# One attention and expert layer on one core: value projection for four heads at a time, bias columns copied by VectorE, another order of steps

## What was changed

The value projection multiplies a block of 128 tokens by the weights of two pairs (256 columns) and is done every second step's worth at a time, half of it in each step, in two parts (`va`, `vb`). The bias columns of two token blocks are packed side by side, so that four transposes fill one bank (`aug`) where eight filled two, and VectorE alone copies the rows out, in four pieces of 32x512. The causal maxima are written back to PSUM, not to a bf16 tile in SBUF. Several steps are put at other chunk numbers.

```diff
-PERIOD = [("aug0", 1), ("aug1", 1), ("q0", 2), ("q1", 2), ("sum1", -1), ("mx", 0), ("v0", 1), ("pr0", -1), ("pr1", -1),
-          ("nk0", 2), ("nk1", 2), ("mgu", 0), ("nq0", 2), ("nq1", 2), ("gate", 2), ("v1", 1), ("mrow", 1), ("meo", 0),
-          ("sum0", 0), ("k0", 3), ("k1", 3)]
+PERIOD = [("aug", 1), ("sum1", -1), ("q0", 2), ("q1", 2), ("mx", 0), ("pr0", -1), ("pr1", -1), ("va", 0), ("nk0", 2),
+          ("nk1", 2), ("mgu", 0), ("nq0", 2), ("nq1", 2), ("gate", 2), ("vb", 0), ("mrow", 1), ("sum0", 0), ("meo", 0),
+          ("k0", 3), ("k1", 3)]
...
+            def load_wv(m):
+
+                if 2 * m < NPAIR:
+                    wait(sp, S["wv_hi_ready"], m)
+                    wait(sp, S["wv_lo_ready"], m)
+                    for k in range(2):
+                        sp.dma_start(vraw[:, k * P:(k + 1) * P], w3[pair(2 * m + k), :, 2 * P:3 * P]
+                                     ).then_inc(S["wv_in"], 16)
...
-                load_wv(s + 2)
+                if s % 2 == 1:
+                    load_wv((s + 3) // 2)
...
-                o = spare(f"v{c}", p)
-                for j in range(4):
-                    at = batch(p) * T + c * CH + j * P
-                    last = mm3(o[:, j * P:(j + 1) * P], xh[:, at:at + P], xl[:, at:at + P], vh[:, :], vl[:, :])
+                o = spare(("va", "vb")[h], s)
+                for j in range(2):
+                    at = batch(2 * m) * T + (4 * (s % 2) + 2 * h + j) * P
+                    last = mm3(o[:, 2 * j * P:2 * (j + 1) * P], xh[:, at:at + P], xl[:, at:at + P], vh[:, :], vl[:, :])
                 last.then_inc(S["spare_ready"], 1)
...
-            def bias_rows(p):
-
-                pe.wait_ge(S["bias_ready"], p + 1)
-                for c in range(2):
-                    o = spare(f"aug{c}", p)
-                    for j in range(4):
-                        last = nc.tensor.transpose(o[:, j * P:(j + 1) * P], R[:, 4 * c + j, :], ident)
-                    last.then_inc(S["spare_ready"], 1)
+            def bias_rows(p):
+
+                pe.wait_ge(S["bias_ready"], p + 1)
+                o = spare("aug", p)
+                for j in range(TB // 2):
+                    last = nc.tensor.transpose(o[:, j * P:(j + 1) * P], R[:, j, :], ident)
+                last.then_inc(S["spare_ready"], 1)
...
+                    if i == 1 and s > 0:
+                        row_sums(s - 1, 1)
                     if i == 1 and prep:
                         project(s + 2, 0)
-                    if i == 2 and s > 0:
-                        row_sums(s - 1, 1)
                     if i == 2:
                         moe_step(s, i)
-                    if i == 3 and nxt:
-                        values(s + 1, 0)
-                    if i == 4 and s > 0:
+                    if i == 3 and s > 0:
                         project_out(s - 1)
-                    if i == 5 and prep:
+                    if i == 4 and prep:
+                        values(s, 0)
                         head_norm(s + 2, 1)
-                    if i == 6:
+                    if i == 5:
                         moe_step(s, i)
-                    if i == 7 and prep:
+                    if i == 6 and prep:
                         head_norm(s + 2, 0)
-                    if i == 8 and prep:
-                        gate(s + 2)
                     if len(maxima) == 4:
                         max_chunk(s + 1, maxima[3])
+                    if i == 7 and prep:
+                        gate(s + 2, range(TB))
+                    if i == 8 and prep:
+                        values(s, 1)
                     if i == 9 and nxt:
-                        values(s + 1, 1)
-                    if i == 10 and nxt:
                         max_row(s + 1)
+                    if i == 9:
+                        row_sums(s, 0)
                     if i == 10:
                         moe_step(s, i)
-                        row_sums(s, 0)
...
-                    if i == 0 and nxt:
-                        take_bias(s + 1)
...
-                o, free = taken("aug1", p)
+                o, free = taken("aug", p)
                 for a in range(2):
-                    v.tensor_copy(KM[p % 2][AUG:AUG + 32, a, CH:T], o[AUG + 32 * a:AUG + 32 * a + 32, :]
-                                  ).then_inc(S["bias_rows_1"], 1)
+                    rows_of = KM[p % 2][AUG:AUG + 32, a, :].rearrange("r (j e q) -> r e j q", e=2, q=P)
+                    for e in range(2):
+                        v.tensor_copy(rows_of[:, e, :, :], o[D * e + 32 * a:D * e + 32 * a + 32, :].rearrange(
+                            "r (j q) -> r j q", q=P)).then_inc(S["bias_rows"], 1)
...
-                    v.tensor_tensor_reduce(biased[:, g % 2, 0:w], SM[:, g % 2, 0:w], causal[:, CH - w:CH], 1.0, NEG,
+                    v.tensor_tensor_reduce(SM[:, g % 2, 0:w], SM[:, g % 2, 0:w], causal[:, CH - w:CH], 1.0, NEG,
                                            ALU.add, ALU.max, o).then_inc(S["max_taken"], 1)
```

More of the change, by code:

```diff
@@ L70 @@
           8: range(20, 24)}
-PREP = ["k0", "k1", "q0", "q1", "nk0", "nk1", "nq0", "nq1", "gate"]
-PERIOD = [("aug0", 1), ("aug1", 1), ("q0", 2), ("q1", 2), ("sum1", -1), ("mx", 0), ("v0", 1), ("pr0", -1), ("pr1", -1),
-          ("nk0", 2), ("nk1", 2), ("mgu", 0), ("nq0", 2), ("nq1", 2), ("gate", 2), ("v1", 1), ("mrow", 1), ("meo", 0),
-          ("sum0", 0), ("k0", 3), ("k1", 3)]
-ORDER = [(_n, 0) for _n in PREP + ["aug0", "aug1"]] + [(_n, 1) for _n in PREP[:-1]]
-ORDER += [("mrow", 0), ("v0", 0), ("v1", 0), ("gate", 1), ("k0", 2), ("k1", 2)]
+PREP = ["k0", "k1", "q0", "q1", "nk0", "nk1", "nq0", "nq1"]
+PERIOD = [("aug", 1), ("sum1", -1), ("q0", 2), ("q1", 2), ("mx", 0), ("pr0", -1), ("pr1", -1), ("va", 0), ("nk0", 2),
+          ("nk1", 2), ("mgu", 0), ("nq0", 2), ("nq1", 2), ("gate", 2), ("vb", 0), ("mrow", 1), ("sum0", 0), ("meo", 0),
+          ("k0", 3), ("k1", 3)]
+USES = {"va": NPAIR - 2, "vb": NPAIR - 2}
+ORDER = [(_n, 0) for _n in PREP + ["gate", "aug"]] + [(_n, 1) for _n in PREP]
+ORDER += [("mrow", 0), ("gate", 1), ("va", -2), ("vb", -2), ("va", -1), ("vb", -1), ("k0", 2), ("k1", 2)]
 for _s in range(NPAIR):
-    ORDER += [(_n, _s + _d) for _n, _d in PERIOD if 0 <= _s + _d < NPAIR]
+    ORDER += [(_n, _s + _d) for _n, _d in PERIOD if 0 <= _s + _d < USES.get(_n, NPAIR)]
 ORDER += [("sum1", NPAIR - 1), ("pr0", NPAIR - 1), ("pr1", NPAIR - 1)] + [("ft", _g) for _g in range(4)]
@@ L137, in layer @@
         acc = ACC[:, 0:N]
-        R = ACC[:, 3 * T:4 * T].rearrange("p (j r) -> p j r", r=P)
+        RT = sb("bias_columns", [P, TB * 64])
+        R = RT[:, :].rearrange("p (j r) -> p j r", r=P)
+        R4 = RT[:, :].rearrange("p (t a r) -> p t a r", a=2, r=32)
         xh, xl = sb("xn_hi", [P, N], r32), sb("xn_lo", [P, N], r32)
@@ L143, in layer @@
         wh, wl = sb("w_hi", [P, 2 * P], r32), sb("w_lo", [P, 2 * P], r32)
-        vraw = sb("wv_raw", [P, P])
-        vh, vl = sb("wv_hi", [P, P], r32), sb("wv_lo", [P, P], r32)
+        vraw = sb("wv_raw", [P, 2 * P])
+        vh, vl = sb("wv_hi", [P, 2 * P], r32), sb("wv_lo", [P, 2 * P], r32)
         RAW = sb("qk", [P, 2, T])
@@ L154, in layer @@
         QX, KX = ([XX[i][:, k, :, :] for i in range(2)] for k in range(2))
-        V = [sb(f"v{i}", [P, TB, 2, D]) for i in range(2)]
+        V = [m.rearrange("p (k t a d) -> p k t a d", k=2, a=2, d=D)
+             for m in (sb("values", [P, 2 * T])[:, :], ACC[:, 2 * T:4 * T])]
         ones_col = sb("ones_columns", [P, D])
@@ L162, in layer @@
         causal = sb("causal_of_max", [P, CH])
-        biased = sb("causal_scores", [P, 2, CH], bf16)
         mrow = sb("minus_max_row", [2 * TB, P], r32)
@@ L230, in layer @@
             "v_ready", "u2_ready", "gate_abs", "gate_exp", "gate_ln", "gs", "causal_ready",
-            "bias_ready", "bias_rows_0", "bias_rows_1",
+            "bias_ready", "bias_rows",
             "max_scores", "max_taken", "max_ready", "mrow_ready", "mrow_in", "scores", "probs_ready",
@@ L383, in project, with values @@
                     mm3(o, wh[:, w], wl[:, w], xh[:, tokens], xl[:, tokens]).then_inc(S["spare_ready"], 1)
[L385 to L389, removed]
-                o = spare(f"v{c}", p)
-                for j in range(4):
-                    at = batch(p) * T + c * CH + j * P
-                    last = mm3(o[:, j * P:(j + 1) * P], xh[:, at:at + P], xl[:, at:at + P], vh[:, :], vl[:, :])
+            def values(s, h):
+                m = s // 2 + 1
+                if s % 2 == 0 and h == 0:
+                    pe.wait_ge(S["wv_hi_ready"], m + 1)
+                    pe.wait_ge(S["wv_lo_ready"], m + 1)
+                o = spare(("va", "vb")[h], s)
+                for j in range(2):
+                    at = batch(2 * m) * T + (4 * (s % 2) + 2 * h + j) * P
+                    last = mm3(o[:, 2 * j * P:2 * (j + 1) * P], xh[:, at:at + P], xl[:, at:at + P], vh[:, :], vl[:, :])
                 last.then_inc(S["spare_ready"], 1)
@@ L401, in head_norm, with gate @@
```

(125 more changed lines are left out.)

## The computation

```python
x  = L0_attn_x                       # (2, 1024, 128), float32
xn = layernorm(x)
# attention, 16 heads of 64
q, k, v = (xn @ Wq), (xn @ Wk), (xn @ Wv)            # per head (1024, 64)
q, k = rmsnorm(q, q_rms_w), rmsnorm(k, k_rms_w)
gate = softplus(einsum('bthd,hd->bht', k, u / norm(u)) / 8)
bias = -max(i - j, 0) * softplus(omega) * slopes * gate[j]    # causal
y    = softmax(q @ k.T / 8 + bias) @ v
attn = y @ Wproj
# experts: 32, top 8 of a token, 128 slots each
gu   = einsum('ech,efh->ecf', buf, gate_up_proj)
ffn  = scatter(einsum('ecf,ehf->ech', silu(gate) * up, down_proj) * weight)
out  = x + attn + ffn
```

## Where the time went without the edit

| | us |
|---|---|
| median of 3 runs | 846.06 |
| profiled execution: its time / its span | 849.96 / 847.9 |
| PE busy | 776.9 (92%) |
| PEld busy | 469.2 (55%) |
| DVE busy | 458.6 (54%) |
| ACT busy | 452.2 (53%) |
| POOL busy | 397.4 (47%) |
| mean granted TensorE clock | 0.923 |
| one 32x512 bias copy, L922 (DVE) / L704 (ACT) | 0.692 / 0.589 |

### Profiler output for the unedited kernel

How to read it: one execution, slowest core, us unless ns; L and a number is a source line. 1 busy time by engine, 2 the same in 40 slices (tenths; PEclk the granted TensorE clock), 3 DMA queues, 4 the chain that set the end, 5 groups by cost and what they waited for, 6 DMA issues and landing times.

```text
span 847.9 us, 11770 instructions
## 1 busy us (share of the span) xinstructions
PE 776.9 (92%) x3778; PEld 469.2 (55%) x3778; DVE 458.6 (54%) x1249; ACT 452.2 (53%) x909; POOL 397.4 (47%) x266
## 2 busy tenths in 40 slices
PE   2648899999999999999999999999999999999994
PEld 2434656566555656565565655556565656565541
DVE  6664565554637364553737364564747364656412
ACT  2323366555666555555665555565665556554450
POOL 1020247362645546362645546372646447273651
PEclk9856599989999898989999898999999799999996
DMA  5181531708052350707162350808071352617004
GB/s 147 32 194 20 118 73 20 171 1 178 13 130 60 72 119 12 178 1 159 32 132 59 66 125 7 183 1 179 12 154 38 76 114 48 137 21 161 18 6 106
DMA packets 42041, 71.60 MB, mean 84 GB/s; under 512 B 6747, under 2 KB 27995, under 8 KB 41980
## 3 DMA queue, kind: packets, MB, share of 16 engines
q1 hardware_dynamic: 35324, 66.00, 33.9%
q0 software_dynamic: 6144, 4.72, 3.4%
q10 hardware_dynamic: 512, 0.13, 0.1%
HBM read 14.17 MB, written 5.65 MB: 23 GB/s over the span
## 4 chain that ended last, share of the span: by engine, by line
PE 68%; DMA 9%; DVE 9%; SPq 9%; issue 2%; ACT 2%; POOL 0%; DVEq 0%; ACTq 0%; POOLq 0%
PE AV L464 15%; PE SM L431 10%; PE ST L446 8%; PE XB L401 7%; PE ST L447 6%; DMA w_raw<-in_w 6%; SPq L294 4%; PE XB L409 3%; PE XB L473 3%; PE XB L362 3%; SPq L299 3%; SPq L290 2%; PE XB L363 2%; PE XB L364 2%; PE XB L491 2%
## 5 line engine op out<-in xcount | busy, mean ns | idle before, releaser
L1240 POOL TENSOR_TENSOR prob_sums<-prob_sums,probs 128x1024 f32<-128x1024 f32 (+3 forms) x112 | 212.4, 1897 | 150.2 <-ACT probs L758 132.5
L431 PE MATMUL SM<-KM,QM 96*128 96x512 f32 (+3 forms) x384 | 167.5, 442 | 16.9 <-DVE row_max_halves L947 9.7
L758 ACT ACTIVATE probs<-ST 128x512 f32<-128x512 f32 (+3 forms) x320 | 133.1, 461 | 87.7 <-PE ST L452 56.7
L944 DVE CUSTOM_DVE_ANT_0 causal_scores<-SM,causal_of_max 128x128 bf16<-128x128 f32 (+3 forms) x256 | 123.8, 489 | 103.1 <-PE SM L431 95.1
L446 PE MATMUL ST<-cross 128*128 128x512 f32 (+3 forms) x384 | 143.2, 380 | 6.2 <-ACT prob_sums L758 4.5
L464 PE MATMUL AV<-probs,v 128*64 128x512 f32 (+3 forms) x640 | 143.0, 527 | 0.5 <-ACT probs L758 0.5
L431 PEld LDWEIGHTS SM<-KM,QM 96*128 96x128 f32 x384 | 73.2, 192 | 114.3 <-issue 43.3
L447 PE MATMUL ST<-QM,KM 97*128 97x512 f32 (+3 forms) x384 | 133.7, 355 | 0.0
L947 DVE TENSOR_REDUCE row_max_halves<-SM 128x1 f32<-128x512 f32 x128 | 88.3, 690 | 40.0 <-PE SM L431 39.5
L446 PEld LDWEIGHTS ST<-cross 128*128 128x128 f32 x384 | 75.2, 196 | 51.7 <-issue 23.5
L1226 POOL DMA_INDIRECT residual_and_experts<-expert_rows,slot_token_pair x32 | 51.9, 1622 | 80.7 <-DMA residual_and_experts<-expert_rows,slot_token_pair 78.2
(11 more groups left out here) (137 smaller groups left out, 1218.5 us busy)
## 6 DMA issues: line engine op xcount, KB each, us to landing
cross<-qk_hi SPq DMA_DIRECT2D x64, 256.0 KB
cross<-qk_lo SPq DMA_DIRECT2D x64, 256.0 KB, 6.7
KM<-qk_hi SPq DMA_DIRECT2D x32, 256.0 KB, 3.8
QM<-qk_hi SPq DMA_DIRECT2D x32, 256.0 KB, 4.6
w_gate_up<-in_gup SPq DMA_DIRECT2D x16, 192.0 KB, 6.2
w_raw<-in_w SPq DMA_DIRECT2D x16, 128.0 KB, 7.3
w_down<-in_dwn SPq DMA_DIRECT2D x16, 96.0 KB, 6.7
token_table<-attn_out_T SPq DMA_DIRECT2D x1, 1280.0 KB, 5.7
```

The source lines that it names most:

```text
L431: mm(SM[:, g % 2, 0:w], QM[b][0:MROW, a, ib * P:(ib + 1) * P], KM[b][0:MROW, a, j0:j0 + w], start=True, stop=True).then_inc(S["max_scores" ...
L758: fn(probs(s, i)[:, a, :], ST[:, a, 0:w], ACT.Exp).then_inc(S["probs_ready"], 1)
L944: v.tensor_tensor_reduce(biased[:, g % 2, 0:w], SM[:, g % 2, 0:w], causal[:, CH - w:CH], 1.0, NEG, ALU.add, ALU.max, o).then_inc(S["max_ta ...
L1240: g_.tensor_tensor(sums, sums, probs(s, i), ALU.add).then_inc(S["sums_added"], 1)
```

## On the chip

Slower: a run takes 1.1% more time than it did.

The kernel after took 855.87 us (median of 20 runs, 847.06 to 864.02), the kernel before 846.57 us (20 runs): a ratio of 1.0111, 95% interval 1.0077 to 1.0144. The change made the kernel about 1% slower. The profiled execution took 854.94 us, its span is 853.0 us.

What follows compares the result with a forecast made beforehand. TensorE was taken as the bound: 1.7 us per step saved, less up to 0.5 us turned into wait, leaves 18 to 26 us over some 15 steps, less start and tail. Predicted 822 us, range 803 to 842.

Steps and rivals of the forecast that it cites:

- the moved steps would be neutral: Row sums and output projection done one chunk earlier were said to look neutral; no time was put on them.
- a little more: Addition to the 26 us saved over some 15 steps, where the granted clock is below full; no size given.
- the wide products save their time: Value projection on TensorE: 24 narrow matmuls (2.67 us) become 12 wide ones (about 1.44 us), 1.2 us saved per step.
- 1.7 us per step for values and transposes together: TensorE's saving per step of about 45 us: 1.2 us from value matmuls, about 0.5 us from four fewer transposes.
- near tie: Second query projection's turn waits on about 2.8 us of bias-row copies, against 3 us of TensorE work in between.
- the rival: Four serial copies hold the bank, later work slips about 2.5 us per step: 858 us; slower by over 1% given 0.10.
- the 0.5 us saved by four transposes turns into wait: Saved ahead of ScalarE's w_raw load, which starts with the step, so TensorE waits longer; 1.2 to 1.7 us per step remain.
- near 28: Busy time read for VectorE and ScalarE mid-run, in us per 50, against about 49 for TensorE.

## Looking back

### Why the prediction was wrong

The main cause of the measured outcome: the new order puts the gate's 16 two-column matmuls (1.7 us) behind the last row-maximum chunk of chunk 7. That last chunk waits 0.92 us in each step for VectorE's two scalings of the queries, so TensorE stands with only one 0.2 us matmul between the wait and the gate; during the gate or right behind it the granted clock falls to half in 12 of 13 steps. With only the gate moved ahead of that chunk the kernel took 814.1 us, with only VectorE's scalings put behind the second row maximum 815.5 us, and with the gate moved and a 0.91 us wait put in front of it again 857.4 us. The change as made took 855.9 us.

The numbers per step below are means of thirteen steps in the middle of the run. "Waits" is TensorE's idle time, "clock" is what the granted clock below full speed took, "work" is the rest of the step. The change took 1.33 us of work off a step and added 1.70 us of waits, and the clock, whose loss the wide value products alone cut from 2.36 to 0.53 us, still took 2.10.

- The step that failed is that the moved steps would be neutral, a term put at nothing. Only the row sums and the output projection were looked at; the gate, which had covered VectorE's scalings, was not. Waits rose from 0.83 to 2.53 us per step, 0.92 at this one place; 0.55 us of it is a wait of the row sums for their bank, ahead of which VectorE now has the gate's bias arithmetic and the copy of the values to do.
- The sum had no term for the granted clock but "a little more" where it is below full, and the stretch that it was read from was one at 1.00. In the kernel before the clock took 2.36 us per step, more than all of the work that was to be saved.
- That the wide products save their time was right: 0.11 us apart as 128-column matmuls, 0.12 us as 256-column ones. Predicted were 1.7 us per step for values and transposes together; the work fell by 1.33 us, 1.08 of it with the value projection alone made wide. The term was about a quarter too large. The spacing that the Trainium skill gives for bf16 matmuls back to back (TensorE: Matmul & The Clock Gate, Wait — 56ns, not 53.3ns?) is about 56 ns for 128 columns and, worked out from its rule as an estimate, 109 ns for 256. The trace has 0.11 and 0.12 us for these products, which load weights for each matmul, so the narrow ones differ by a factor of two from that rule, and the measurement decides.
- The bank of bias rows was expected to be a near tie, and the rival was that four serial copies hold it and cost 858 us. The near tie held: no wait for those copies shows in the thirteen steps (one of 1.69 us came ahead of them), and with all of VectorE's new work at the old places the kernel took 818.5 us. That the rival's time is close to the measured one is luck.
- That the 0.5 us saved by four transposes turns into wait came out in size, by luck, and not in mechanism. The forecast was a longer wait of TensorE behind ScalarE's load of the projection weights; that wait, 0.32 us per step before, is gone. In its place TensorE stands 0.44 us right behind the four transposes for ScalarE's exponentials; the eight transposes used to cover that.
- The reading of the two other engines as busy "near 28" us in 50 was low: the row says 29.2 for VectorE and 31.2 for ScalarE. Nothing hangs on it.

With the gate moved the kernel is at 814.1 us, inside the predicted 803 to 842. But of the 3.0 us that a step lost there against the kernel before, 2.36 came from the clock, which the sum did not have, and only 0.63 from work less waits: the agreement with 822 would be luck too.

Left open: why the clock fell in 9 of 13 steps of the kernel before, where no wait stands ahead of the gate (it fell 0.2 to 1.6 us behind the gate there, ahead of the narrow value matmuls that follow). With the value projection alone made wide it fell in 4 of 13. Nor did a run put a wait of other lengths ahead of the gate, or matmuls of other widths behind the wait.

### What to carry to other kernels

When TensorE is the bound, a product moved by one place can uncover work of another engine that it used to hide; look, for each short wait that a new order makes, at what TensorE does right behind it. Here a wait of 0.9 us per step ahead of matmuls with two columns cost 43 us over the run, some three times the waits' own sum, since the clock went with it, while a wait of 1.05 us ahead of wide matmuls left the clock at full. Divide a step into work, waits and clock before summing; a saving in the first can be lost, or doubled, in the third.

### What the runs showed of the hardware

- The granted clock fell to 0.50 (1.2 GHz) though TensorE had been idle for only 0.9 us (once 1.3): what it did before was that wait and the 1.7 us of two-column matmuls, and the clock fell during these or at most 1.7 us behind them, in 12 of 13 steps. The gate without the wait ahead of it let the clock fall in 0, 2, 2 and 4 of 13 steps in the kernels with wide value products, and in 9 of 13 in the kernel before with its narrow ones.
- A causal maximum on VectorE whose masked scores go to PSUM in float32 takes longer to hand out its result than one that writes them to SBUF in bf16 (no run parts the place from the type). With only this put back in the kernel after, the read of the accumulator took 83 ns again. The instruction groups of the kernel before and, below it, of the kernel after (in the first, line 944, the scores go to the bf16 tile) show the read of the accumulator at 83 and at 141 ns:

```profile
L944 DVE DVE_READ_ACCUMULATOR2_ANT row_max<- 128x1 f32 x128 | 10.6, 83 | 0.0
```

```profile
L943 DVE DVE_READ_ACCUMULATOR2_ANT row_max<- 128x1 f32 x128 | 18.0, 141 | 0.0
```
